# Fp4 rounding, set-up and three weight splits of GpSimd placed in the expert stage, and phase wrapping in 12 pieces on VectorE

## The diff under test

GpSimd's list is put in another order: the first low part as soon as its high part is there, two more once TensorE has done the first unit, then the constants, then (after the new W0) the fp4 rounding with the fourth low part in its middle. TensorE waits for each low part ahead of units 0, 4, 8 and 12. VectorE masks the exponents at unit 9. The phases are wrapped by VectorE, in two halves of six instructions of 128x512 each, one piece after units 16 and 23 to 31 and two after unit 17. The fp4 transposes move from units 15, 17 and 19 to 16, 18 and 19.

```diff
@@ experts_tensor
-                if k in (15, 17, 19):
-                    turn_fp4((k - 15) // 2)
+                if k in (16, 18, 19):
+                    turn_fp4((16, 18, 19).index(k))
...
-            pe.wait_ge(pool_done, done(wl, "w12l.3"))
             for k in sets:
...
+                if k in (0, 4, 8, 12):
+                    pe.wait_ge(pool_done, done(wl, f"w12l.{k // 4}"))
@@ experts_vector
+            def reduced_phases():
+
+                for h in range(2):
+                    c = slice(T * h, T * h + T)
+                    yield next_(dve.tensor_scalar(turns[:, c], SIN[:, c], 1.0 / (2.0 * np.pi), 1.5 * 2.0 ** 23, ALU.mult, ALU.add), f"k0.{h}")
+                    yield next_(dve.tensor_scalar(turns[:, c], turns[:, c], 1.5 * 2.0 ** 23, None, ALU.subtract), f"k1.{h}")
+                    for i, part in enumerate(TWO_PI_PARTS):
+                        yield next_(dve.scalar_tensor_tensor(SIN[:, c], turns[:, c], -part, SIN[:, c], ALU.mult, ALU.add), f"r{i}.{h}")
+                    yield next_(dve.tensor_scalar(SIN[:, c], SIN[:, c], PI_BELOW, -PI_BELOW, ALU.min, ALU.max), f"clip.{h}")
...
+                if k == 9:
+                    dve.wait_ge(pool_done, done(wl, "qv"))
+                    dve.tensor_scalar(qtmp.bitcast(i32), qw.bitcast(i32), 0x7F800000, None, ALU.bitwise_and).then_inc(dve_done, step(md, "qe"))
+                if k == 16:
+                    dve.wait_ge(pool_done, done(wl, "w12l.3"))
+                if k in (16, 17) or k >= 23:
+                    for _ in islice(phases, 2 if k == 17 else 1):
+                        pass
@@ prepare_gpsimd
-            pool.wait_ge(rest_in, 64)
-            then_wait(pool.tensor_scalar(kk, SIN[:], 1.0 / (2.0 * np.pi), 1.5 * 2.0 ** 23, ALU.mult, ALU.add), "k0")
-            then_wait(pool.tensor_scalar(kk, kk, 1.5 * 2.0 ** 23, None, ALU.subtract), "k1")
-            for k, part in enumerate(TWO_PI_PARTS):
-                then_wait(pool.tensor_scalar(TURNS, kk, -part, None, ALU.mult), f"turns{k}")
-                then_wait(pool.tensor_tensor(SIN[:], TURNS, SIN[:], ALU.add), f"r{k}")
-            then_wait(pool.tensor_scalar(SIN[:], SIN[:], PI_BELOW, -PI_BELOW, ALU.min, ALU.max), "clip")
-
-            for k in range(4):
+            def low_half(k):
+
                 c = slice(2 * T * k, 2 * T * k + 2 * T)
                 pool.wait_ge(act_done, done(ga, f"w12h.{2 * k + 1}"))
                 pool.tensor_tensor(w12l[:, c], w("w12", 2 * T * k, 2 * T * k + 2 * T), w12h[:, c].bitcast(f32), ALU.subtract)\
                     .then_inc(pool_done, step(wl, f"w12l.{k}"))
...
+            low_half(0)
+            pool.wait_ge(rest_in, 64)
+            pool.wait_ge(pe_done, done(mp, "h.0"))
+            low_half(1)
+            low_half(2)
...
+            pool.wait_ge(dve_done, done(md, "w0n"))
+            then_wait(pool.tensor_tensor(b16(qw), b16(w_fp4), QR[:, 0:70].unsqueeze(2).to_broadcast([128, 70, QB]), ALU.mult), "qv")
+            pool.wait_ge(dve_done, done(md, "qe"))
+            pool.tensor_scalar(qtmp, qtmp, 1.0, 1.5 * 2.0 ** 22, ALU.max, ALU.mult).then_inc(pool_done, step(wl, "qmagic"))
+            low_half(3)
+            pool.wait_ge(pool_done, done(wl, "qmagic"))
+            then_wait(pool.tensor_tensor(qw, qw, qtmp, ALU.add), "qsum")
+            then_wait(pool.tensor_tensor(qw, qw, qtmp, ALU.subtract), "qround")
+            then_wait(pool.tensor_tensor(b16(qw), b16(qw), QS[:, 0:70].unsqueeze(2).to_broadcast([128, 70, QB]), ALU.mult), "qout")
```

More of the change, by code:

```diff
@@ L258, in build @@
         XS, KC, KS = ([sb(f"{n}{t}", [128, T + 1]) for t in range(2)] for n in ("XS", "KC", "KS"))
-        COS, TURNS = w("w3", 0, SEQ), SR[:, 13 * T:15 * T]
+        COS, _ = w("w3", 0, SEQ), None
         QT = w("w12", 7 * T - 4 * QH, 7 * T).rearrange("p (a c) -> p a c", a=4)
@@ L409, in build @@
         Wso4 = w("l2_Wso", p=32)
-        kk, qw, qtmp = SR[:, 9 * T:11 * T], SR[:, 9 * T:9 * T + 768 + QH], SR[:, 12 * T:12 * T + 768 + QH]
+        turns, qw, qtmp = w("w12", 0, 2 * T), SR[:, 9 * T:9 * T + 768 + QH], SR[:, 12 * T:12 * T + 768 + QH]
         w_fp4 = W[:, at["q_gate"][0]:at["q_gate"][0] + 768 + QH]
@@ L626, in gradients_vector @@
                 (chain(normalised(6), router(dve, chained, 1)), 0, 4),
-                (chain(normalised(7), quant_exponents(dve)), 0, 4),
+                (normalised(7), 0, 4),
                 (router(dve, chained, 2), 0, 0),
@@ L822, in new_weights @@
                     act.activation(us, bank[0][:], ACT.Silu).then_inc(act_done, step(ma, f"us.{t}"))
-                elif k in (16, 18):
-                    name, to = ("qg", QgT) if k == 16 else ("qu", QuT)
+                elif k in (17, 18):
+                    name, to = ("qg", QgT) if k == 17 else ("qu", QuT)
                     act.wait_ge(pe_done, done(mp, name))
@@ L930, in first_norm @@
                 yield
-            later = first_norm()
+            def reduced_phases():
[6 more added lines that the diff above has]
+                    yield next_(dve.tensor_scalar(SIN[:, c], SIN[:, c], PI_BELOW, -PI_BELOW, ALU.min, ALU.max), f"clip.{h}")
+            later, phases = first_norm(), reduced_phases()
+            dve.wait_ge(rest_in, 64)
             for k in sets:
@@ L1045, in quant_scales @@
             dve.tensor_scalar(QR[:, 0:70], QR[:, 0:70], 1.0 - 2.0 ** -24, None, ALU.mult).then_inc(dve_done, step(gd, "qn"))
-        def quant_exponents(dve):
-            dve.wait_ge(pool_done, done(wl, "qv"))
-            yield dve.tensor_scalar(qtmp.bitcast(i32), qw.bitcast(i32), 0x7F800000, None, ALU.bitwise_and).then_inc(dve_done, step(gd, "qe"))
         fsil = S[13:15]
@@ L1175, in linear_scalar @@
                 ffn_scalar(act, ap, aa, ad, 1, c, t)
-            act.wait_ge(pool_done, done(wl, "clip"))
+            act.wait_ge(dve_done, done(md, "clip.1"))
             act.wait_ge(pe_done, done(mp, "w.31"))
```

## What the kernel has to compute

```python
# layer 0, attention part: one gradient step of a small memory, then its use
pre1 = k @ W0.T; a1 = silu(pre1); err = clip(a1 @ W1.T - v, -5, 5)
g1 = clip(einsum('bsd,bse->de', 2/S * err, a1), -1, 1)   # and g0 alike
W0n = (1 - alpha) * W0 - lr * g0;  W1n = (1 - alpha) * W1 - lr * g1
# layer 0, feed-forward part: 8 experts, top 2, every expert computed
h1, h2 = split(einsum('btd,ehd->bteh', x, w12))
y = sum(total_probs[..., None] * einsum('bteh,edh->bted', silu(h1) * h2, w3))
# layer 3, attention part: needs the cosine and sine of the phases
pos_cos, pos_sin = cos(pos_phases), sin(pos_phases)
# layer 3, feed-forward part: weights rounded to fp4 in blocks of 16
scale = max(max(abs(xb)) / 6, 1e-12)
q = GRID[searchsorted(MID, abs(xb / scale))] * sign(xb) * scale
```

## The kernel as it stood

| what | us |
|---|---|
| median of 3 runs | 312.79 |
| the profiled execution, its own time | 311.58 |
| its span, slowest core (core 6; the others 304.5 to 308.2) | 309.8 |
| busy in the span: TensorE, VectorE, ScalarE, GpSimd | 249.6, 219.4, 116.4, 81.5 |
| gradient stage, up to the first gating product | 0 to 101 |
| expert stage | 101 to 185 |
| granted TensorE clock, 31.5 to 61 us | 0.65 |
| granted TensorE clock, 61 to 78 us | 1.00 |
| granted TensorE clock, 101 to 185 us | 1.00 |
| GpSimd busy from 31.5 to 61, 61 to 78, 78 to 86, 86 to 101 us | 25.3, 0, 7.7, 10.1 |

### Its profile

One profiled execution on the slowest core, in us unless ns is written; L12 is line 12 of the kernel. 1 busy time (PEld: TensorE's weight loads), 2 busy tenths in 40 slices (PEclk: granted clock), 3 DMA queues, 4 the chain that ended last, 5 costly groups with the idle time before them and its releaser, 6 DMA issues.

```text
span 309.8 us, 3654 instructions; the slowest of 8 cores (304.5 to 309.8 us)
## 1 busy us (share of the span) xinstructions
PE 249.6 (81%) x1266; PEld 191.2 (62%) x1266; DVE 219.4 (71%) x586; ACT 116.4 (38%) x207; POOL 81.5 (26%) x84
## 2 busy tenths in 40 slices
PE   1998681899689999999997995993689969958345
PEld 1866550677567888888886883782436844435244
DVE  2799699987852476456664468367979596398894
ACT  1252650244322223423241353645276143862111
POOL 0009999400894000000000000002330001377650
PEclk9999685599959999999999998798759977955957
DMA  7997000000000400000000000000000000000000
GB/s 182 258 350 300 0 0 0 0 2 1 1 2 0 152 2 0 2 0 0 3 0 0 2 0 0 0 4 0 0 1 0 2 1 0 0 0 2 0 0 34
DMA packets 1890, 10.09 MB, mean 33 GB/s; under 512 B 336, under 2 KB 720, under 8 KB 1360
## 3 DMA queue, kind: packets, MB, share of 16 engines
q1 hardware_dynamic: 1872, 9.86, 10.1%
HBM read 9.59 MB, written 0.26 MB: 32 GB/s over the span
## 4 chain that ended last, share of the span: by engine, by line
PE 52%; DVE 27%; DMA 8%; ACT 7%; issue 4%; SPq 2%; DVEq 0%
PE bank L723 9%; DMA W<-pack_dram 8%; PE bank L712 4%; PE bank L710 4%; PE bank L711 4%; PE bank L444 2%; DVE TOK L603 2%; DVE SR L650 2%; PE bank L507 2%; PE bank L1531 2%; DVE SR L648 2%; PE bank L513 2%; PE bank L1074 2%; PE bank L298 2%; PE bank L1117 1%
## 5 line engine op out<-in xcount | busy, mean ns | idle before, releaser
L938 DVE TENSOR_TENSOR SR<-SR,bank 128x512 f32<-128x512 f32 x32 | 22.0, 687 | 34.9 <-ACT SR L852 32.1
L852 ACT ACTIVATE SR<-bank 128x512 f32<-128x512 f32 x32 | 19.1, 597 | 57.5 <-PE bank L712 52.4
L723 PEld LDWEIGHTS bank<-W,SR 128*128 128x128 f32 x256 | 32.7, 191 | 3.1 <-issue 1.2
L723 PE MATMUL bank<-W,SR 128*128 128x128 f32 x256 | 33.5, 275 | 0.0
L1490 POOL MEMSET W<- 1x512 f32 x2 | 1.0, 517 | 118.0 <-DVE TOK L1218 118.0
L710 PE MATMUL bank<-xl,w12h 128*128 128x512 f32 x64 | 27.8, 435 | 0.0
L712 PE MATMUL bank<-xh,w12h 128*128 128x512 f32 x64 | 25.4, 396 | 0.0
L711 PE MATMUL bank<-xh,w12l 128*128 128x512 f32 x64 | 25.0, 390 | 0.0
L444 PEld LDWEIGHTS bank<-W,SR 128*128 128x128 f32 x96 | 13.3, 156 | 18.0 <-issue 9.4
L444 PE MATMUL bank<-W,SR 128*128 128x128 f32 x96 | 16.3, 298 | 7.7 <-DVE SR L663 7.7
L865 DVE SCALAR_TENSOR_TENSOR TOK<-bank,ROUTE,TOK 128x128 f32<-128x128 f32 x64 | 18.0, 344 | 3.5 <-PE bank L723 3.4
(11 more groups left out here) (403 smaller groups left out, 622.4 us busy)
## 6 DMA issues: line engine op xcount, KB each, us to landing
W<-pack_dram SPq DMA_DIRECT2D x1, 3072.0 KB, 24.3
W<-pack_dram SPq DMA_DIRECT2D x1, 1546.5 KB, 17.7
TOK<-ints_dram SPq DMA_DIRECT2D x1, 1152.0 KB, 6.3
TOK<-tok_dram SPq DMA_DIRECT2D x2, 512.0 KB, 7.9
TOK<-tok_dram SPq DMA_DIRECT2D x1, 1024.0 KB, 12.3
W<-pack_dram SPq DMA_DIRECT2D x1, 581.5 KB, 7.3
SIN<-phase_dram SPq DMA_DIRECT2D x1, 512.0 KB, 12.4
ROWS<-rows_dram SPq DMA_DIRECT2D x1, 323.0 KB, 12.9
```

The source lines that it names most:

```text
L723: p = pe.matmul(blk(bank[6 + m % 2], i), blk(gt[k % 3], i), w("w3", 256 * (m % E) + 128 * c, 256 * (m % E) + 128 * c + 128), start=(c == 0 ...
L852: act.activation(sil[c], bank[2 + 2 * c][:], ACT.Silu).then_inc(act_done, step(ma, f"sil.{k}"))
L938: dve.tensor_tensor(gt[k % 3], sil[c], bank[3 + 2 * c][:], ALU.mult).then_inc(dve_done, step(md, f"gated.{k}"))
```

## Timing with the edit

The changed kernel takes 294.26 us, the median of 4 runs (293.51 to 298.23), against 312.65 us (309.48 to 315.06) for the kernel before, beside it on the same chip. The profiled execution took 294.71 us.

What follows compares the result with a forecast made beforehand. VectorE was taken to set the gradient steps' pace while GpSimd works, TensorE to be busy throughout the expert stage. A 21 us gain less 2.5 us of costs gave 18.5 us net: 295 us, range 290 to 301.

Steps and rivals of the forecast that it cites:

- The main cause: Gradient stage: VectorE's instructions that read and write only SBUF are held until GpSimd's long instruction ends.
- The gain of the gradient stage: Three disturbed gradient steps: 13 us saved in the first, 1.5 in the second, 6.4 in the third; 21 us, all on the path.
- VectorE's gating products and combines: Expert stage: VectorE's large instructions there read PSUM, and GpSimd was expected not to hold them.
- The fourth split: Expert stage: it stands behind exponent mask and 4 us multiply, ending some 1.5 us after TensorE wants it for unit 12.
- The cost of the expert stage: Late fourth split, some 1.5 us, plus wrapping pieces, about 1 us; 2.5 us taken off the gain.
- the wrapping on VectorE: Expert stage: pieces in front of a combine or low half at units 17, 25 and 31 cost about 1 us together.
- 21 less 2.5: Whole kernel: gradient-stage gain of 21 us less expert-stage costs of 2.5 us, net 18.5 us.
- The strongest way to the other side: Expert stage: GpSimd holds gating products too, kernel about 326 us; slower by over 2% given 0.02.

## Review

### Why the prediction was right, and where a term was too small

The prediction was 295 us (290 to 301), and the kernel takes 294.3 us instead of 312.7. The main cause is as predicted: in the gradient stage GpSimd's long instructions had held VectorE's products, normalisations and roots that work on SBUF alone until they ended, and VectorE's pace there is the pace of the stage. The prediction had said this of all of VectorE's instructions on SBUF and all long ones of GpSimd, which is too wide: VectorE's statistics of one SBUF tensor were not held (six took 1.24 us beside GpSimd's sum of two tensors and alone), and beside GpSimd's multiplication by one constant (2.77 us) two products kept their 0.69 us each. With GpSimd's work moved out, the stage is 81.1 us instead of 101.3 (median of the cores). It is shown twice. In the kernel before, three normalisations of 128x128 took 7.04 us beside GpSimd's splits (the instructions of 2.3 us that make the low parts of w12); they take 0.86 us alone. And when the phase wrapping was run on GpSimd in the changed kernel once more, into memory that nobody reads, the stage became 7.4 us longer at once. With the splits alone put back it was 4.1 us longer, with the fp4 rounding alone 7.8 us. These three sum to 19.3 of the 20.2 us, by about 1 us the better for the spread of the cores: counted from the third of the eight steps on, they sum to 16.4 of 18.9 us.

The Trainium skill says the same of the mechanism, on its page "SBUF — State Buffer", section "Who interferes with whom": VectorE and GpSimd share a pair of SBUF ports; a VectorE instruction in a 2-port mode, or with two SBUF inputs beside a GpSimd instruction that reads SBUF, blocks until the other is done if GpSimd's began first, and one with at most one SBUF input outside those modes does not. The traces agree on most pairs: the product with two SBUF inputs took 3.53 us instead of 0.69, while those with one input in PSUM kept 0.69 us, and six statistics of one SBUF input kept 1.24 us. The normalisations, held too, have one SBUF input and two numbers per partition; whether they run in a 2-port mode no trace shows. In one kind of pair the traces differ, and they decide: in the kernel before, two products with two SBUF inputs took their 0.69 us each while GpSimd multiplied a tensor in SBUF by one constant.

Point by point:

- The gain of the gradient stage was put at 21 us, from steps of 22.1, 8.3 and 13.2 us that should fall to about 9, 6.7 and 6.7. On the slowest core of the changed kernel they are 10.8, 6.6 and 7.0 us. Over the medians of the cores the three steps gave 11.4, 1.6 and 6.0 us, 19.0 in all, and the stage 20.2. Right in mechanism, 2 us too high for the three steps. Another 1.9 us came from the first of the eight steps (8.7 us before, 6.8 after), which the forecast had at nothing: on the slowest core it had been 6.8 us before the change too, on five others it took 8.4 to 9.7 us, with GpSimd's wrapping beside its end.
- VectorE's gating products and combines, which read PSUM, were expected not to be held in the expert stage. Right: 0.69 us and 1.12 us for four, right beside the 4.04 us multiply of GpSimd. This is what makes the move pay.
- The fourth split (the last low part of w12) was expected 1.5 us too late for unit 12. TensorE waited 1.9 us, and the span from unit 11 to 12 grew by 2.2. With this split moved ahead of the constants the wait was gone and the expert stage was 2.1 us shorter (292.6 us in all).
- The cost of the expert stage was put at 2.5 us and is 4.7. This term was too small, in three parts. The wait for the split cost 2.2 us instead of 1.5. The second part is the clock, which the prediction had at nothing: behind the wait the slowest core had a granted clock of 0.67 for some 5 us, and the span from unit 12 to 13 was 3.8 us instead of 2.3. Five of the eight cores spent 89.8 us in the expert stage; the other three, which spent 88.2, kept their clock there.
- The third part is the wrapping on VectorE. It was to cost about 1 us at units 17, 25 and 31, and cost 1.4. By the spans from one gating product to the next, against the kernel before, it cost 0 at 17, 0.5 us at 25, 0.7 at 29 and 0.2 at 31. At 25 a piece of 0.43 us stands ahead of the low half of the normalised input, for which TensorE waits 2.1 us instead of 1.6. A piece of 0.68 us behind unit 28 stands ahead of the key bias, for which TensorE then waits 0.5 us; this makes the span from 29 to 30 longer. No run took these pieces out. But GpSimd does nothing there, and with the splits or the fp4 rounding put back on GpSimd in the gradient stage the same spans are longer by the same amounts: the expert stage is then 86.1 us, 1.4 above the 84.7 of the slowest core before.
- Together: 2.2 (unit 11, with the wait) + 1.5 (clock) + 0.5 + 0.7 + 0.2 (wrapping) = 5.1 us, which is 89.8 less 84.7 us, the expert stage of the slowest core after and before.
- What was not foreseen on the other side: the slowest core before spent 124.0 us behind the expert stage, the slowest core after 119.8. The instructions are the same; the medians of the cores differ by 0.4 us only. That core had the lowest granted clock over the span, 0.868 against 0.892 to 0.911. Whether the change makes such a core rarer stays open. For the 4.2 us that the slowest core gained here no step of the prediction stands.
- That the time came within 1 us of the forecast is therefore partly luck. From the slowest core before to the slowest core after, the gradient stage gave 17.9 us, the expert stage took 5.1 and the rest gave 4.2: 17.0 us, where 21 less 2.5 had been forecast. A gain put too high and a cost put too low were made up in part by a gain that nobody had forecast.

The strongest way to the other side, that GpSimd would hold the gating products too and bring the kernel to 326 us, did not come about, as the gating products show: each of the 32 took 0.68 to 0.69 us, before and after, with 26 us of GpSimd's work beside the first 14 of them.

### What to carry to other kernels

Where GpSimd and VectorE work side by side, look for VectorE instructions that take several times what the same shape takes elsewhere, and that end when one of GpSimd ends. Put GpSimd's long SBUF work beside a stage in which VectorE's instructions on the path read PSUM, as the gating product does for one of its two inputs, even if that stage is the fullest for TensorE: 26 us of it went beside the expert stage without making one gating product longer. Then price each new hand-over with what stands behind it in GpSimd's list, and add to a wait of TensorE the slower products that may follow it.

### What the runs showed of the hardware

- Not every instruction of GpSimd holds VectorE for its whole length. With the phase wrapping run on GpSimd once more into memory that nobody reads (core 4): beside GpSimd's sum of two tensors in SBUF, VectorE's product waited to the end (2.75 us against 0.69). Beside a multiplication by one constant (3.09 us, 38.56 to 41.65 us), a 128x16 subtraction took 1.01 us and ended 1.7 us before GpSimd did; it takes 0.18 us alone. Seven more small instructions then ran at their usual 0.17 to 0.18 us, and two that began in GpSimd's last microsecond were held to its end:

```profile
40.72 0.97 DVE L312 TENSOR_SCALAR RT<-RT 128x16 f32<-128x16 f32 x1
40.84 0.85 DVE L315 TENSOR_TENSOR RT<-RT 128x16 f32<-128x16 f32 x1
```

  In the kernel before, the product at 35.17 us and this one behind it were not held at all beside such a multiplication:

```profile
33.82 2.77 POOL L989 TENSOR_SCALAR SR<-SR 128x1024 f32<-128x1024 f32 x1
...
35.90 0.69 DVE L650 SCALAR_TENSOR_TENSOR SR<-SR 128x512 f32<-128x512 f32 x1
```

  A maximum and multiplication by constants (4.0 us) did hold VectorE's product to its end. What tells these forms apart is not shown.
- Time on GpSimd does not follow the size alone. For 128x1024 a multiplication and addition by constants took 1.05 us, a single multiplication by a constant 2.78 us. For 128x1120 a maximum and multiplication took 4.0 us, with and without a VectorE instruction held by it. On other cores single ones of those of 128x1024 took up to 0.6 us more.
- A wait of 2 us was followed by a lower clock of TensorE on some cores and not on others: with the fourth split early, the same wait of 2.1 us at unit 26 was followed by a granted clock of 0.50 on core 2 and of 1.00 on core 0, a difference of 1.6 us.
